# Four graph layers in one kernel: who evicts the second convolution's products

**Trace summary.** One profiled execution on the slowest core, in us unless ns is written; L12 is line 12 of the kernel. 1 busy time (PEld: TensorE's weight loads), 2 busy tenths in 40 slices (PEclk: granted clock), 3 DMA queues, 4 the chain that ended last, 5 costly groups with the idle time before them and its releaser, 6 DMA issues. The chain is left out here.

```text
span 4009.5 us, 65708 instructions
## 1 busy us (share of the span) xinstructions
PE 2917.9 (73%) x19190; PEld 2450.0 (61%) x19190; DVE 2402.5 (60%) x8708; ACT 1893.3 (47%) x4552; POOL 2680.0 (67%) x2656
## 2 busy tenths in 40 slices
PE   4600377776766477767766899889887998699997
PEld 1100266665555477667765777677776777477776
DVE  6857688887999644444443233323334777577777
ACT  5848443333555444555555333223333776444444
POOL 6755376646777477777775777677776777475550
PEclk9855699998999788888888999999998999899999
DMA  2369655557999555656554555545556999677774
GB/s 68 97 209 329 197 171 162 159 159 220 294 293 289 179 172 170 184 167 189 175 175 149 157 183 181 176 150 179 177 181 204 308 312 312 195 229 232 219 230 148
DMA packets 444473, 799.95 MB, mean 200 GB/s; under 512 B 69106, under 2 KB 111174, under 8 KB 444146
## 3 DMA queue, kind: packets, MB, share of 16 engines
q1 hardware_dynamic: 302658, 510.60, 39.6%
q0 software_dynamic: 86448, 182.61, 17.6%
q10 hardware_dynamic: 55040, 102.78, 6.7%
HBM read 498.86 MB, written 296.87 MB: 198 GB/s over the span
## 5 line engine op out<-in xcount | busy, mean ns | idle before, releaser
L1997 POOL DMA_INDIRECT t_in_a<-table_a,idx_w x882 | 919.6, 1043 | 397.6 <-issue 269.8
L1997 POOL DMA_INDIRECT t_in_a<-table_b,idx_w x882 | 928.1, 1052 | 369.1 <-issue 362.1
L2130 ACT ACTIVATE feat<-wide 128x512 f32<-128x512 f32 x490 | 290.6, 593 | 942.7 <-PE wide L2022 938.7
L2022 PE MATMUL wide<-t_in_c,t_in_a 128*128 128x172 f32 x2940 | 538.9, 321 | 215.4 <-DMA t_in_a<-table_b,idx_w 157.5
L2097 PEld LDWEIGHTS wide<-weights,feat 128*128 128x128 f32 x3920 | 512.2, 195 | 188.8 <-issue 182.7
L2022 PEld LDWEIGHTS wide<-t_in_c,t_in_a 128*128 128x128 f32 x2940 | 445.8, 195 | 241.2 <-DMA t_in_a<-table_b,idx_w 177.2
L2288 DVE TENSOR_TENSOR t_node_y<-wide,bias 128x512 f32<-128x512 f32 x294 | 200.8, 684 | 646.0 <-PE wide L2097 645.9
L2166 ACT ACTIVATE t_node_h<-t_node_y,scale 128x128 f32<-128x128 f32 x1176 | 468.4, 485 | 195.7 <-DVE scale L2339 194.2
L2097 PE MATMUL wide<-weights,feat 128*128 128x128 f32 x3920 | 528.7, 279 | 30.8 <-DVE t_node_y L2294 28.4
L2518 POOL DMA_INDIRECT t_in_a<-table_a,idx_w x294 | 288.4, 981 | 212.6 <-PE wide L2539 107.7
L2216 DVE TENSOR_TENSOR t_in_c<-span_w,loc_w 128x1032 f32<-128x1032 f32 x294 | 360.1, 1225 | 55.5 <-PE wide L2022 55.5
(11 more groups left out here) (326 smaller groups left out, 5429.4 us busy)
## 6 DMA issues: line engine op xcount, KB each, us to landing
t_in_b<-table_a SPq DMA_DIRECT2D x196, 512.0 KB
t_in_b<-table_b SPq DMA_DIRECT2D x147, 512.0 KB
xs<-t_node_y SPq DMA_DIRECT2D x147, 512.0 KB
t_in_x<-xs SPq DMA_DIRECT2D x147, 512.0 KB
table_b<-t_node_h ACTq DMA_DIRECT2D x98, 512.0 KB
table_a<-t_node_h ACTq DMA_DIRECT2D x98, 512.0 KB
t_in_x<-in_x SPq DMA_DIRECT2D x194, 256.0 KB
table_a<-t_node_h SPq DMA_DIRECT2D x49, 512.0 KB
```

What stands on the lines that cost most here:

```text
L1997: pool.indirect_dma_start(out=got_rows[:, n % DS, h * WIN + j, :], out_offset=None, in_=st.table, in_offset=bass.IndirectOffsetOnAxis(ap=i ...
L2022: last = nc.tensor.matmul(by_g[:, :, p0:p0 + WP], got_rows[:, k, h * WIN + j, :], window[:, n % MR, h * WIN + j, :].rearrange("p (g q) -> ...
L2130: nc.scalar.activation(flat_half(q), sum_bank(q)[:, :], ACT.Copy).then_inc(flat.of(q), 1)
```

**Old kernel.**

| what | value |
|---|---|
| median time of 3 runs | 4011.58 us (4008.95 to 4017.34) |
| the profiled execution | 4011.61 us, span 4009.5 us |
| TensorE / VectorE busy over the span | 73% / 60% |
| ScalarE / GpSimd busy over the span | 47% / 67% |
| eviction in the second convolution (line 2294) | 280 in us 1000 to 1300, 341 ns mean |
| product in the second convolution (line 2097) | 560 in us 1000 to 1300, 281 ns mean |
| bytes moved | 799.95 MB, 200 GB/s over the span |

**Computes.**

```python
def gcn_conv(x, W, b, src, dst, n):
    xw = x @ W
    deg = jnp.ones((n,), x.dtype).at[dst].add(1.0)
    dinv = jax.lax.rsqrt(deg)
    norm = dinv[src] * dinv[dst]
    msg = xw[src] * norm[:, None]
    out = jax.ops.segment_sum(msg, dst, num_segments=n)
    out = out + xw * (dinv * dinv)[:, None]
    return out + b
...
h = jax.nn.relu(gcn_conv(x, W1, b1, src, dst, n))
h = jax.nn.relu(gcn_conv(h, W2, b2, src, dst, n))
return h
...
h = jnp.maximum(_layernorm(x, axis=-1), 0.0)
x = x + _L0_gnn_ref(h, edge_index, L0_gnn_W1, L0_gnn_b1, L0_gnn_W2, L0_gnn_b2)
h = jnp.maximum(_layernorm(x, axis=-1), 0.0)
x = x + _L1_gnn_ref(h, edge_index, L1_gnn_W0, L1_gnn_W1, L1_gnn_W2)
```

**Patch.** In the second convolution ScalarE evicts the products, 128 nodes at a time, with the node's scale; VectorE adds the bias to the block of 1024 nodes in one instruction, and then does the residual as before. The first convolution and the other stages keep their code.

```diff
+            def scaled_by_act(st):
+                return st.kind == "conv" and st.y_to is not None
...
+                    def conv_post(q):
+                        n, h = q // 2, q % 2
+                        made.wait(act, q)
+                        if h == 0 and n >= DS:
+                            put_y.wait(act, n - DS)
+                            normed_.wait(act, n - DS)
+                        for g in range(HG):
+                            at = blocks[n][1] * G + h * HG + g
+                            last = nc.scalar.activation(node_y[:, n % DS, h * HG + g, :], spread(made_bank(q), g), ACT.Copy,
+                                                        scale=dinv[:, at:at + 1])
+                        last.then_inc(left.of(q), 1)
...
                                 if st.mean and lo <= n - 1 < hi:
                                     mean_post(2 * (n - 1) + h)
+                                if scaled_by_act(st) and lo <= n - 1 < hi:
+                                    conv_post(2 * (n - 1) + h)
...
                         if not st.gin and not st.mean:
+                            chain.link(dve, v.tensor_tensor(node_y[:, k], node_y[:, k],
+                                                            bias[:, st.b:st.b + 1, :].to_broadcast([P, G, P]), ALU.add))
                             last = v.scalar_tensor_tensor(out=node_y[:, k], in0=node_y[:, k], scalar=0.0, in1=in_x[:, k],
                                                           op0=ALU.max, op1=ALU.add)
...
-                            if lo <= b < hi and not st.mean:
+                            if lo <= b < hi and not st.mean and not scaled_by_act(st):
                                 post(b, (0,))
...
-                            if lo <= b < hi and not st.mean:
+                            if lo <= b < hi and not st.mean and not scaled_by_act(st):
                                 post(b, (1,))
```

**After the run.** Faster: a run takes 0.93% less time than it did.

| | median us | runs | lowest to highest |
|---|---|---|---|
| before | 4016.72 | 5 | 4008.95 to 4017.50 |
| after | 3979.34 | 5 | 3972.61 to 3987.09 |

The ratio is 0.9907 (95% interval 0.9892 to 0.9922): 37 us less, where 17 us were forecast. The profiled execution of after is its slowest, 3987.09 us.

The account below looks back on a forecast made before the run. VectorE would fall from 8.54 to about 7.8 us per block, but DMA traffic (8.06 us) and gathers (8.0 us) would hold 8.2 us: 0.34 us less in 49 blocks, 17 us in all, giving 3995 us, range 3983 to 4009 us.

Parts of the forecast that it names:

- That VectorE sets the pace: Second convolution before the change: VectorE is busy 97 of 100 us, residuals following every 8.54 us without an idle gap.
- VectorE's sum: Second convolution: evictions leave VectorE (about 2.07 us), an addition of 1.23 plus about 0.1 us comes; 8.54 becomes about 7.8 us per block.
- That ScalarE has room: Second convolution: eight evictions at 0.29 us raise ScalarE from 4.47 to 6.8 us per block, which still fits into 7.8 us.
- The way to a slower kernel: ScalarE's evictions each wait out four products: 6.8 becomes 9.0 us, kernel near 4034 us; unlikely, slower by over 0.2% given 0.10.
- the saved 0.74 us will not all come back: Second convolution: of VectorE's 0.74 us saved per block only 0.34 us shows, since DMA and gathers hold the block at 8.2 us.
- The last stage's 309 GB/s: DMA limit on the second convolution: 2.49 MB per block at the last stage's rate takes 8.06 us.
- The gathers' 8.0 us per block: GpSimd limit on the second convolution: the last stage's 75 gathers in 100 us make 8.0 us per block of six.

**Why the prediction was right about the direction and short by half.**

The main cause: in the second convolution VectorE's own sequence of instructions is the period of a block, before and after the change, and the change shortens it from 8.54 to 7.65 us. Over the stage the average period fell from 8.56 to 7.74 us, 39.5 us in 48 periods; the kernel gained 37 us. Shown by a kernel that kept the eviction on VectorE and left out half of the statistics there, about 0.8 us: it gained 36 us, without any eviction on ScalarE. Shown from the other side by a kernel with one more VectorE instruction of 1.25 us per block: its period rose by 1.13 us, and it ended 51 us above the changed kernel.

- **That VectorE sets the pace** was right: it had no gap in the block before, and has none after.
- **VectorE's sum.** About 7.8 us were forecast, 7.65 measured. The removed 2.07 us were right. The added instruction took 1.26 us with its ordering wait, where 1.33 were forecast. Before, the residual started 0.19 us after the start of the short instruction ahead of it; the addition now starts 0.07 us after the start of that instruction, which saves another 0.12 us. These two make 0.19 us of less work; the sum came out 0.15 us below the forecast, and the 0.04 us between the two were not traced.
- **That ScalarE has room** was right: 0.28 us per eviction against 0.29 forecast, 84% busy. The way to a slower kernel, evictions that wait out their products, did not come: ScalarE waited 5.9 us in 300 for the products, which TensorE makes while ScalarE normalises.
- **The step that failed: "the saved 0.74 us will not all come back."** Of the 8.54 - 7.8 = 0.74 us per block that VectorE was to save, only 0.34 us were expected to show, because two observed rates were taken as ceilings and 8.2 us per block was set a little above them. The last stage's 309 GB/s, 8.06 us per block, was none: the changed kernel ran at 328 GB/s, and with one more store of 256 KB per block the stretch moved 362 GB/s in the same time. The gathers' 8.0 us per block, from 75 in 100 us, was none either: the changed kernel issued 79, and gathers that nothing held kept a pace of 7.48 us per block. Without these two, the forecast's own sum would have been 49 x 0.74 = 36 us.

Why the gathers' rate misled can be read in the traces. In most blocks of the kernel before, five of six gathers take about 0.94 us with 0.30 us between them, and the sixth takes 1.97 us. The timeline of that kernel, GpSimd and VectorE (start, duration, instruction):

```profile
1202.93 1.22 DVE L2216 TENSOR_TENSOR t_in_c<-span_w,loc_w 128x1032 f32<-128x1032 f32 x1
1202.99 1.97 POOL L1997 DMA_INDIRECT t_in_a<-table_b,idx_w  x1 [0.30 <-issue]
```

and of the kernel after:

```profile
1204.18 1.22 DVE L2321 TENSOR_TENSOR t_node_y<-t_node_y,bias 128x1024 f32<-128x1024 f32 x1
1205.13 1.08 POOL L2000 DMA_INDIRECT t_in_a<-table_b,idx_w  x1 [0.30 <-issue]
1205.43 1.23 DVE L2323 SCALAR_TENSOR_TENSOR t_node_y<-t_node_y,t_in_x 128x1024 f32<-128x1024 f32 x1
1206.52 0.96 POOL L2000 DMA_INDIRECT t_in_a<-table_b,idx_w  x1 [0.30 <-issue]
1206.58 1.23 DVE L2233 TENSOR_TENSOR t_in_c<-span_w,loc_w 128x1032 f32<-128x1032 f32 x1
```

In both, the gather that was stretched ends 0.81 us behind the end of the VectorE instruction that ran when it started (1204.15 to 1204.96; 1205.40 to 1206.21). The next gather of the kernel after starts at 1206.52, just before the residual ends, and is let in at that end, although the mask instruction follows at once. The gathers are held by long VectorE instructions with two inputs in SBUF, and so fall into step with VectorE. Their busy time then shows VectorE's period: 5 x 1.24 + 2.27 = 8.5 us before, 5 x 1.25 + 1.38 = 7.6 us after. Nothing in the wait column says so; it reads "issue". Their own floor is 7.48 us per block, measured with residual, mask and bias instructions left out, so that no such VectorE instruction was there.

The Trainium skill, in "SBUF — State Buffer", section "SBUF: two separate sides", states this as a lock: VectorE and GpSimd share one pair of ports, and an instruction of VectorE with two SBUF inputs blocks a GpSimd one that reads SBUF, until it ends. The 1.97 us above agree with the waiting of the gather. The page also says that the lock is held for the whole instruction and that the other engine then blocks fully; on VectorE's side the traces here do not show that: the residual that started 0.30 us into the gather shown, 0.78 us before that gather's end, took 1.23 us, as all 49 did (1224 to 1227 ns).

The same mechanism limits what can be gained. With the bias addition left out of the changed kernel, VectorE had 1.25 us less to do per block and the kernel was about 20 us slower than the changed one, at 8.28 us per block. VectorE was no longer the pacemaker, the gathers were, and they were held for longer: 1.10 us in the mean, against 0.97 us in the changed kernel. When the mask instruction was also moved away from the residual, so that the two did not stand back to back, the period came down to 7.99 us.

TensorE's granted clock differed as well. The windows without the addition, with the mask also moved, and with none of the three long instructions (the last three numbers of a line are the granted clock, as a share of 2.4 GHz, the DMA share and GB/s):

```profile
1100.00:1200.00 100.00, 74.25 (x480) 68.07 (x480) 75.19 (x328) 76.17 (x224) 78.17 (x72) 0.86 0.91 306
...
1100.00:1200.00 100.00, 76.00 (x528) 69.02 (x528) 79.56 (x346) 82.14 (x245) 76.34 (x78) 0.93 0.95 319
...
1100.00:1200.00 100.00, 79.72 (x559) 72.93 (x558) 52.35 (x325) 84.54 (x256) 75.62 (x81) 0.93 0.98 333
```

In the changed kernel the clock was 1.00 there. The kernel with none of the long instructions was the fastest at 0.93, with 7.48 us per block, so a clock of 0.93 alone does not make a longer period. What part the step from 0.93 to 0.86 has in the 8.28 us was not tested; TensorE waited for gathers in 72 of 280 us there.

That the addition and its ordering wait happen to leave the gathers a gap in the changed kernel is an inference from the timeline; it was not tried by itself. Why the gathers keep meeting these instructions when they set the pace themselves, and why only some are held through the second of two, was not isolated either.

**What to carry to other kernels.**

When one engine runs without a gap, what you take off it comes back as long as that engine keeps the pace. It can end before another engine's bare sum of durations is reached, and going further can even cost time: here the next engine's bare sum was 7.48 us per block, but with 1.25 us more taken off VectorE the period rose from 7.74 to 8.28 us. A rate that another engine or the DMA happens to show while it is paced by the first, or in another stage, is not a ceiling. Find the floor of an engine from the shortest spacing of its instructions (0.94 + 0.30 us here), not from the mean. Where GpSimd issues gathers, look at which long VectorE instruction overlaps the stretched ones before taking their time as their own; their order on VectorE counts too: with one of them moved the period fell from 8.28 to 7.99 us, by the same instructions.

**What the runs showed of the hardware.**

- A gather by indirect DMA of 128 rows took 0.94 us on GpSimd, and up to 2.58 us when it started under VectorE instructions of about 128x1024 with two SBUF inputs; it then ended about 0.82 us behind the end of the one under which it started, or of the next one. Of the gathers that started under a residual with the mask right behind it, all 9 of the kernel before, all 45 of the kernel after and all 44 of the kernel with half of the statistics ended 0.82 us behind the residual; without the bias addition 20 of 37 did, and 17 ended 0.82 us behind the mask. Beneath the evictions from PSUM (0.34 us each, eight in a row) and the statistics, gathers kept 0.94 us.
- With one more store of 256 KB per block than the changed kernel makes, the one core moved 362 GB/s, loads, gathers and stores together, in the same time, with a DMA busy share of 1.04; that share cannot be read as the part of a limit that is used. The Trainium skill, in "HBM Reference", section "Specifications (TRN2)", gives about 358 GB/s as a core's share when both cores of a pair stream, and more for a core alone; the 362 GB/s agree with that, since one core ran here.
- Leaving the bias addition out took 1.25 us per block off VectorE, which had set the pace, and made the kernel about 20 us slower.
